# Softplus of the second attention without the absolute value: max(x, min(ln(1 + e^x), 40))

### What is the reference?

```python
def _pope(x, angles):
    cos, sin = (jnp.cos(angles), jnp.sin(angles))
    mu1, mu2 = jnp.split(jax.nn.softplus(x), 2, axis=-1)
    return jnp.concatenate([mu1 * cos - mu2 * sin, mu1 * sin + mu2 * cos], axis=-1)
...
query_r = _pope((c_q @ W_qr).reshape(B_, L_, N_HEAD, D_ROPE), angles_q[None, :, None, :])
kr_sel = (x @ W_kr)[bi, idx]
key_r = _pope(kr_sel, angles_k[None, None, :, :])
```

### Which lines change?

Softplus is taken from e^x directly. ACT's Abs goes, and with it the buffer `AB` and the semaphore `abs`; Exp reads the projection from PSUM and has no scale of -1. DVE's instruction takes the logarithm as its first operand and the projection as its second, and computes max(min(ln(1 + e^x), 40), x): where e^x would run over, x itself is the result. The number of DVE instructions stays. The buffers of this stage that are declared behind `AB` move down by its size.

```diff
--- before.py
+++ after.py
@@ -29,6 +29,7 @@
 WORDS = -(-TILES // PER_WORD)
 EPS = 1e-5
 BIG = 3.0e38
+LINEAR = 40.0
 def bc(ap, shape):
     return ap.broadcast_to(shape)
 def f(ap):
@@ -99,7 +100,6 @@
         second = ExitStack()
         xl = sb("xl", [128, 2, 128], F32, second)
         xlT = sb("xlT", [128, 2, 128], F32, second)
-        AB = sb("AB", [128, 18, 32], F32, second)
         EX = sb("EX", [128, 18, 32], F32, second)
         LG = sb("LG", [128, 18, 32], F32, second)
         SPL = sb("SPL", [128, 18, 2, 16], F32, second)
@@ -170,7 +170,7 @@
         pv_done, o_scaled, o_masked, o_halved, o_summed, wo_done, x1_ready = (sem("pv_done"), sem("o_scaled"), sem("o_masked"), sem("o_halved"),
             sem("o_summed"), sem("wo_done"), sem("x1_ready"))
         b = {n: sem("b_" + n) for n in (
-            "zeroed", "shift", "xl", "turned", "xlT", "qkv", "abs", "exp", "ln", "copied", "blocks", "sp", "mc", "ms", "rot",
+            "zeroed", "shift", "xl", "turned", "xlT", "qkv", "exp", "ln", "copied", "blocks", "sp", "mc", "ms", "rot",
             "T_first", "T_keys", "T_second", "xt_first", "keys", "xt_second", "s", "max", "sub", "se", "pt", "pt_out",
             "pv", "inv", "on", "os", "o", "x2")}
         c = {n: sem("c_" + n) for n in (
@@ -438,9 +438,7 @@
                 a.activation(xlT[:, :, :].rearrange("p s n -> p (s n)"), bank[0][:, 0:256], ACT.Copy).then_inc(b["xlT"], 1)
             def softplus_exp(n):
                 a.wait_ge(b["qkv"], n + 1)
-                a.activation(by_bank(AB[:, :, :]), qkv[:, :, 1, :], ACT.Abs).then_inc(b["abs"], 1)
-                a.wait_ge(b["abs"], n + 1)
-                a.activation(EX[:, :, :], AB[:, :, :], ACT.Exp, scale=-1.0).then_inc(b["exp"], 1)
+                a.activation(by_bank(EX[:, :, :]), qkv[:, :, 1, :], ACT.Exp).then_inc(b["exp"], 1)
             def softplus_log(n):
                 a.wait_ge(b["exp"], n + 1)
                 if n >= 1:
@@ -650,8 +648,8 @@
             def rotate(n):
                 v.wait_ge(b["ln"], n + 1)
                 v.wait_ge(b["copied"], n + 1)
-                v.scalar_tensor_tensor(out=SPL[:, :, :, :].rearrange("p (b g) a d -> p b (g a d)", b=3), in0=qkv[:, :, 1, :], scalar=0.0,
-                                       in1=by_bank(LG[:, :, :]), op0=ALU.max, op1=ALU.add).then_inc(b["sp"], 1)
+                v.scalar_tensor_tensor(out=SPL[:, :, :, :].rearrange("p (b g) a d -> p b (g a d)", b=3), in0=by_bank(LG[:, :, :]), scalar=LINEAR,
+                                       in1=qkv[:, :, 1, :], op0=ALU.min, op1=ALU.max).then_inc(b["sp"], 1)
                 v.wait_ge(b["sp"], n + 1)
                 halves = SPL[:, :, :, :].rearrange("p g a d -> p (g a) d")
                 full = [128, 36, 16]
```

### What did one profiled run look like?

The page is one execution under the profiler, slowest core; times in us unless marked ns, Lnnn a source line. Parts: engine busy times, 40 slices in busy tenths (PEclk is TensorE's granted clock), DMA queues, the critical chain, the costliest instruction groups (busy, mean ns, idle before and its releaser), DMA issues.

```text
span 502.5 us, 13923 instructions
## 1 busy us (share of the span) xinstructions
PE 426.8 (85%) x4047; PEld 349.0 (69%) x4047; DVE 323.5 (64%) x969; ACT 296.4 (59%) x876; POOL 207.0 (41%) x482
## 2 busy tenths in 40 slices
PE   3899999999999999999878998888788688869760
PEld 3576767777776777777557787787777577758650
DVE  6488888888888888888756888887222222223225
ACT  4688888888888888888758876322122122212223
POOL 1545455555555455554310000000466655666530
PEclk9999999999999999999999999977889978998875
DMA  6272111111111111110000000020655555555316
GB/s 181 66 265 63 41 41 32 42 31 42 31 42 34 39 42 31 42 31 10 2 1 1 1 2 0 1 85 1 193 171 181 158 149 147 178 159 168 110 31 247
DMA packets 31999, 38.86 MB, mean 77 GB/s; under 512 B 5952, under 2 KB 29184, under 8 KB 31712
## 3 DMA queue, kind: packets, MB, share of 16 engines
q1 hardware_dynamic: 29040, 33.33, 22.1%
q0 software_dynamic: 2496, 5.12, 3.1%
q10 hardware_dynamic: 432, 0.02, 0.1%
HBM read 33.80 MB, written 4.65 MB: 77 GB/s over the span
## 4 chain that ended last, share of the span: by engine, by line
PE 31%; another core or an unknown queue 5%; ACT 5%; DVE 5%; issue 3%; DMA 2%; POOL 0%; POOLq 0%; DVEq 0%; ACTq 0%; SPq 0%
PE PS L1091 13%; PE PS L1099 4%; PE PS L950 3%; PE PS L980 2%; PE PS L1083 1%; PE PS L996 1%; PE PS L1076 1%; PE PS L830 1%; ACT SE L471 1%; PE PS L987 1%; PE PS L963 1%; DMA Y<-y_table 1%; DMA XG<-x_table,IDX 1%; DVE xe L693 1%
## 5 line engine op out<-in xcount | busy, mean ns | idle before, releaser
L397 ACT ACTIVATE PR<-PS,nmax 128x257 f32<-128x257 f32 x256 | 118.1, 474 | 32.7 <-DVE nmax L584 32.6
L584 DVE TENSOR_REDUCE nmax<-PS 128x1 f32<-128x257 f32 x256 | 90.5, 416 | 18.3 <-PE PS L874 17.6
L804 DVE TENSOR_TENSOR H<-PS,SG 128x384 f32<-128x384 f32 x39 | 21.8, 558 | 77.6 <-PE PS L1091 32.3
L881 PE MATMUL PS<-I,PR 128*128 128x128 f32 x512 | 66.8, 274 | 0.0
L346 POOL DMA_INDIRECT XG<-x_table,IDX x39 | 38.0, 974 | 56.1 <-DVE IDX L798 44.5
L1091 PE MATMUL PS<-XGT,GC 128*128 128x128 f32 x234 | 38.6, 307 | 24.8 <-ACT XGT L524 21.1
L881 PEld LDWEIGHTS PS<-I,PR 128*128 128x128 f32 x512 | 58.1, 142 | 0.3 <-issue 0.3
L357 POOL DMA_INDIRECT y_table<-YS,IDY x39 | 38.6, 988 | 44.7 <-DVE YS L809 40.7
L300 POOL TENSOR_TENSOR O<-OM 128x64 f32<-128x64 f32 x64 | 20.5, 321 | 85.0 <-DVE OM L607 85.0
L529 ACT ACTIVATE SG<-PS 128x384 f32<-128x384 f32 x39 | 19.2, 491 | 60.7 <-PE PS L1091 52.7
L1091 PEld LDWEIGHTS PS<-XGT,GC 128*128 128x128 f32 x234 | 33.2, 214 | 28.3 <-ACT XGT L524 23.4
(11 more groups left out here) (191 smaller groups left out, 850.1 us busy)
## 6 DMA issues: line engine op xcount, KB each, us to landing
CR<-ctxT SPq DMA_DIRECT2D x64, 128.0 KB, 2.1
GC<-w_gate SPq DMA_DIRECT2D x39, 192.0 KB
UC<-w_up SPq DMA_DIRECT2D x39, 192.0 KB
Y<-y_table SPq DMA_DIRECT2D x4, 512.0 KB, 5.0
DW<-w_down SPq DMA_DIRECT2D x1, 1536.0 KB, 6.1
NAMES<-lanes SPq DMA_DIRECT2D x1, 1344.0 KB, 8.9
X<-x SPq DMA_DIRECT2D x4, 256.0 KB, 4.4
x_table<-xe SPq DMA_DIRECT2D x4, 256.0 KB, 2.4
```

The costliest lines, as they stand in the source:

```text
L397: a.activation(PR[:, j % 2, gr, 0:S], src, ACT.Exp, bias=bias, accum_out=rsum[:, j % 2, gr:gr + 1]).then_inc(exped, 1)
L584: v.tensor_reduce(nmax[:, gr:gr + 1], bank[gr][:, 0:S], AX.X, ALU.max, negate=True).then_inc(max_ready, 1)
L881: ins = t.transpose(bank[4 + ch][:, 128 * gr:128 * gr + 128], PR[:, j % 2, gr, KC * ch:KC * ch + KC], I128[:, :])
```

### How fast was the old version?

| | us |
|---|---|
| median of 3 runs | 477.55 |
| the runs | 476.52 to 477.6 |
| span of the profiled execution | 502.5 |
| PE busy in the span | 426.8 (85%) |
| DVE busy | 323.5 (64%) |
| ACT busy | 296.4 (59%) |
| POOL busy | 207.0 (41%) |

### What was expected?

The prediction took ACT's softplus chain to bound the filling, and PE's groups, then DVE's X, ST and SPL, the full pairs. Gains of 0.71 + 0.71 + 0.35 = 1.77 us took 477.55 to 475.78, range 474.7 to 477.3.

### Faster or slower?

Change in run time: -0.61%.

The changed kernel took 474.49 us (median; 473.34 to 476.49), the kernel before 477.67 us beside it (475.71 to 479.87). The ratio is 0.9939, with an interval of 0.9921 to 0.9957: faster by 2.9 us, between 2.1 and 3.8. The forecast was 475.8, that is 1.8 us less, in a range from 474.7 to 477.3. The direction is as forecast; the median lies 0.2 us under the low end of the range, and the gain is larger than the sum allowed for.

What follows compares the result with a forecast made beforehand.

Steps and rivals of the forecast that it cites:

- the second attention gains in the filling alone: Second attention: pairs 0 to 2, which fill the pipeline, gain 1.77 us in sum; pairs 3 to 7 gain nothing.
- The working by pairs: Gain reaching the path in the filling: 0.71 us in pair 0, 0.71 in pair 1, 0.35 in pair 2.
- Price of Exp from PSUM: ACT's Exp reading the PSUM projection was taken at 651 ns, as the Abs on the same input.
- Price of SPL: DVE's softplus instruction with swapped operands: no change; ends worth 0.06 us won or 0.39 us lost over six times.
- Cover in the full pairs: Pairs 3 to 7: PE's groups hide ACT's gain; idle time ahead of XT grows from 0.45 to about 1.16 us.
- SPL as what sets the period: Full pairs: L950 starts 0.10 us after DVE's SPL ends, which sets the 8.1 us period; the profile says "issue".
- The rival of the overlap: ACT in the filling: a removed Abs is worth only the unheld 0.59 us, sum 1.53, giving 476.0; chance 0.06.
- The rivals of one gain and of eight gains: Pairs: gain had once, 0.71 us, 476.8, chance 0.08; or in every pair, 5.7 us, 471.9, chance 0.02.
- the last of the sum: The filling's 1.77 us carried over whole from the profiled execution to the median: 477.55 - 1.77 = 475.78.
- stretches at the lower clock: PE at 1.2 GHz, worth 1.7 us a stretch; said to come and go little, as runs spread 1.1 us only.
- The clock rival of the prediction: Behind the stage, 1.2 GHz stretches change: one more 477.5, chance 0.10; two 479.2, 0.04; one fewer 474.1, 0.06.

Runs made afterwards that it cites:

- e1: The kernel before with the change made in pairs 3 to 7 alone, AB kept in place: 477.27 us, ratio 0.9993.
- e2: The kernel before with the change made in pairs 0 to 2 alone, AB kept in place: 475.43 us, ratio 0.9949.
- e3: The changed kernel with DVE keeping the PSUM projection as first operand, max twice for min and max: 475.6 us, ratio 0.9963.
- e7: The kernel before with two more Abs, each waited for, in each of pairs 3 to 7: 480.79 us, ratio 1.0064.
- e6: The changed kernel with DVE's SPL moved ahead of the residual of the pair under way: 473.1 us, ratio 0.9921.
- f3: The changed kernel with a delaying memset on DVE ahead of SPL in pairs 3 to 6: 477.1 us, ratio 0.9995.
- e4: The changed kernel with an Abs that nothing reads or waits for ahead of Exp in pairs 0 to 2: ratio 0.9964.
- e0: The kernel before, unchanged, run again with a profile of its own: 477.64 us, ratio 0.9986.
- f2: The changed kernel with SPL ahead of the residual, run a second time beside the changed kernel: 472.66 us, ratio 0.9898.
- e5: The kernel before with two more Abs, each waited for, in each of pairs 0 to 2: 485.07 us, ratio 1.0157.

### Why was the prediction right, and where it fell short?

*That the second attention gains in the filling alone: right, shown.* e1 against e2, and the column A to S. The working by pairs was 0.71, 0.71 and 0.35; the profile has 0.72, 0.72 and 0.33, together 1.77 at pair 3 and 1.78 at the stage's end.

*Price of Exp from PSUM: right.* 650 ns, the row of Abs on the same input. *Price of SPL: right.* 743 ns, against 746 in the kernel before and in e3.

*Cover in the full pairs: right, with its size ahead of XT too small by 0.1 us.* XT's idle time grew to 1.17 us as forecast; e7 used the cover up and found the unheld overlap on top of it.

*SPL as what sets the period, behind the name "issue": right, shown* by e6 and f3 from both sides.

*The rival of the overlap: falls.* It would have left 1.53 us; links with a wait were worth 0.72 each, and e4 shows the unheld price beside it, 0.54. *The rivals of one gain and of eight gains fall* by the starts of L948 and by e1.

*The step that fell short is the last of the sum:* "I carry 1.77 us over as it is", with a scatter of half a microsecond to each side from three runs. Ten runs of the kernel before spread over 4.2 us, and the range was too narrow by that at its lower end. Four kernels have this same filling: the changed one twice, e2 and e3. Their 46 executions average 475.30 us, and 86 executions of the kernel before beside these, with e0 and e1, average 477.71: 2.41 us, with an error of 0.24 if the executions are taken as independent. So the times show some 0.6 us more than the 1.78 of the filling, and 0.9 in the changed kernel's own 22 executions (474.91 against 477.61). In e4 it is 1.2 us over the 0.55 of the stage; in e6 there is nothing over it (3.8 us against 3.74), in f2 again 1.2 (4.9 against 3.72).

*What the scatter is made of was read wrongly:* stretches at the lower clock "seem to come and go little". For 76 of the 86 executions the granted clock is known. It runs from 0.957 to 0.972, and the time goes with it: the 14 executions at 0.962 or less average 479.04 us, the 8 at 0.970 or more 475.82. The 46 executions with the new filling had 0.9671 on average and the 76 had 0.9657. By straight lines of one slope through both groups this is worth 0.3 us of the 2.39 between them, an estimate. At equal clock 2.09 us are left, with an error of 0.21: over the 1.78 of the filling that is 0.3 us, which isn't clear of the noise.

*What stays open* is whether the change itself raised the clock or it was luck, and whether the last 0.3 us is real. The full pairs (e1) and the places of the buffers (e2) add nothing in the stage, though the intervals of these two times are too wide to exclude half a microsecond elsewhere. A router and experts that pay in proportion for a later start fall by e5. Two readings were argued. The stages behind may be a little shorter for an earlier start; the time of f3 fits that, but doesn't decide, and in the profiles their length goes with the clock and not with the start: the experts of e2, begun at 353.97 us, took 105.51 us, those of the changed kernel, begun at 353.12, 107.25. Or the kernel before sometimes falls to the lower clock in its filling, where PE idles 1.64 to 1.70 us, and the changed one with 0.93 to 1.13 us doesn't; e5 shows that such a fall costs 1.6 us, but no profile here caught one in the kernel before, and f3 should then have kept that part. The clock rival of the prediction, with a price of 1.7 us for a stretch at 1.2 GHz behind 326 us, is seen in part: the router's clock is 0.72 to 0.78 and its time 28.1 to 29.2 us, but with the old filling (0.78 in e1, 0.73 in e0) as with the new (0.78 and 0.72 in the two profiles of the changed kernel). That the change moves it isn't shown.

### What carries over to other kernels?

A stage that is pipelined over pairs has two limits, and a removed instruction must be priced in each: here it counted in the three pairs that fill the pipeline and for nothing in the five behind. Look for an engine's idle time ahead of the next instruction to see which of the two a pair is in, and check a gap called "issue" against the ends of all that the instruction waits for, since here a DVE instruction hid behind it and moving that one won more than the change. A link in a chain of waits was worth its whole time here, 0.72 us; the same instruction with nothing waiting for it cost less by the overlap, 0.54 us. Where a gain is smaller than the scatter of the times, compare stage by stage in the profiles, and read each execution's granted clock before explaining what is left.

### What did the runs show of the hardware?

- Two ACT instructions of 128 x 576 that read PSUM start 0.54 us apart without a wait between them, though each lasts 0.65 (e4); with a wait on the one ahead, 0.68 (AB to EX) and 0.72 (EX to LG).
- After 3.00 us of idle PE in this stage the next projection ran at a granted clock of 0.57 and took 3.75 us (e5); after 1.70 us (before) and 0.93 us (after) it ran at full clock, 2.18 us.
- The same experts took 105.51 us at a granted clock of 1.00 (e2) and 108.04 us at 0.97 (e0).
- One execution of the kernel before spent 134 us in the experts, at 154 GB/s, where e0, the same program, spent 108 at 191 GB/s and all others profiled here 105 to 109.
